# Four stages in one block, and a new order at the head of the second attention

**Profile.** One profiled execution on the slowest core, in us unless ns is written; L12 is line 12 of the kernel. 1 busy time (PEld: TensorE's weight loads), 2 busy tenths in 40 slices (PEclk: granted clock), 3 DMA queues, 4 the chain that ended last, 5 costly groups with the idle time before them and its releaser, 6 DMA issues. The chain is left out here.

```text
span 2467.4 us, 34974 instructions
## 1 busy us (share of the span) xinstructions
PE 2155.6 (87%) x12070; PEld 1811.5 (73%) x12070; DVE 1559.3 (63%) x3147; ACT 1131.9 (46%) x3299; POOL 324.9 (13%) x421
## 2 busy tenths in 40 slices
PE   4999999999899989998899999999998698087742
PEld 4888888888678867886788898888886576066520
DVE  5666666666643455676466466466466788984389
ACT  4665655655422226662445345354453337453333
POOL 1222222222200000000102001011010120010000
PEclk9999999999999998999899999999999799598876
DMA  4100111000031100000111001000000300002000
GB/s 155 44 18 27 44 44 43 18 27 18 26 90 51 51 0 1 0 26 1 61 43 35 27 18 35 27 32 21 18 1 1 128 14 1 0 1 103 3 1 34
DMA packets 25575, 79.34 MB, mean 32 GB/s; under 512 B 3408, under 2 KB 9296, under 8 KB 20048
## 3 DMA queue, kind: packets, MB, share of 16 engines
q1 hardware_dynamic: 25424, 77.31, 9.0%
HBM read 75.20 MB, written 2.10 MB: 31 GB/s over the span
## 5 line engine op out<-in xcount | busy, mean ns | idle before, releaser
L57 PE MATMUL banks<-m_nT_hi,o_wide_hi 128*128 128x256 f32 (+1 forms) x800 | 265.1, 331 | 11.8 <-PEq L94 5.6
L58 PE MATMUL banks<-m_nT_lo,o_wide_hi 128*128 128x256 f32 (+1 forms) x800 | 258.1, 323 | 0.0
L59 PE MATMUL banks<-m_nT_hi,o_wide_lo 128*128 128x256 f32 (+1 forms) x800 | 257.9, 322 | 0.0
L57 PEld LDWEIGHTS banks<-m_nT_hi,o_wide_hi 128*128 128x128 f32 x800 | 151.5, 189 | 28.4 <-issue 6.0
L58 PEld LDWEIGHTS banks<-m_nT_lo,o_wide_hi 128*128 128x128 f32 x800 | 151.9, 190 | 15.1
L59 PEld LDWEIGHTS banks<-m_nT_hi,o_wide_lo 128*128 128x128 f32 x800 | 151.4, 189 | 13.3
L1914 ACT ACTIVATE o_wide_hi<-banks 128x1024 fp32r<-128x1024 f32 x64 | 65.8, 1028 | 142.6 <-PE banks L1785 142.6
L614 ACT ACTIVATE a_probs<-a_probs,a_neg_max 128x128 f32<-128x128 f32 x256 | 99.8, 391 | 55.7 <-DVE a_neg_max L733 55.7
L1886 ACT ACTIVATE a_probs<-banks,a_neg_max 128x256 f32<-128x256 f32 x256 | 117.5, 478 | 9.7 <-DVE a_neg_max L1974 9.7
L2006 DVE TENSOR_TENSOR o_wide_lo<-banks,o_wide_hi 128x1024 fp32r<-128x1024 f32 x64 | 78.3, 1224 | 69.0 <-ACT o_wide_hi L1914 69.0
L57 PE MATMUL banks<-a_w_o_hi,a_oT_hi 128*128 128x512 f32 x288 | 114.5, 398 | 4.0 <-DVE a_oT_lo L1406 2.1
(11 more groups left out here) (461 smaller groups left out, 6413.6 us busy)
## 6 DMA issues: line engine op xcount, KB each, us to landing
o_raw<-in_L_xattn_Wq SPq DMA_DIRECT2D x16, 1024.0 KB, 4.9
o_raw_o<-in_L_xattn_Wo SPq DMA_DIRECT2D x16, 1024.0 KB, 5.0
o_raw<-in_L_ffn_Wgu SPq DMA_DIRECT2D x7, 1024.0 KB, 4.8
o_raw_kv<-in_L_xattn_Wkv SPq DMA_DIRECT2D x12, 512.0 KB, 5.7
f_weights<-in_L_ffn_gate_up SPq DMA_DIRECT2D x22, 256.0 KB, 5.7
f_raw_d<-in_L_ffn_Wd SPq DMA_DIRECT2D x7, 512.0 KB, 3.6
f_weights<-in_L_ffn_down SPq DMA_DIRECT2D x11, 256.0 KB, 3.2
m_x<-in_x SPq DMA_DIRECT2D x1, 2048.0 KB, 8.4
```

What stands on the lines that cost most here:

```text
L57: pe.matmul(out, sh, mh, start=first, stop=False)
L58: pe.matmul(out, sh, ml, start=False, stop=False)
L59: return pe.matmul(out, sl, mh, start=False, stop=last)
```

**Starting point.**

| | before |
|---|---|
| median of three runs | 2471.29 us |
| the profiled execution | 2469.18 us |
| its span | 2467.4 us |
| TensorE busy | 2155.6 us (87%) |
| VectorE busy | 1559.3 us (63%) |
| ScalarE busy | 1131.9 us (46%) |
| GpSimd busy | 324.9 us (13%) |
| granted TensorE clock, mean | 0.941 of 2.4 GHz |
| first seam (attention to feed-forward) | near 666 to 672 us |
| second seam (feed-forward to attention) | near 911 to 920 us |
| third seam (attention to feed-forward) | near 1121 to 1126 us |

**Computes.**

```python
x = x + _L0_xattn_ref(_layernorm(x), ctx_4096, mask, Wq, Wk, Wv, Wo, q_norm_w, k_norm_w)   # 32 heads of 128, keys from the context
x = x + _L0_ffn_ref(_layernorm(x), ln_w, gate_w, up_w, down_w)      # RMS norm, silu(x gate) * (x up), down; inner 1792
x = x + _L1_xattn_ref(_layernorm(x), ctx_4096, ctx_4096, Wq, Wk, Wv, Wo)   # 32 heads of 16, 8 key heads
x = x + _L1_ffn_ref(_layernorm(x), base_W, router_W, lora_A, lora_B)       # base product + top-2 of 8 LoRA experts
```

**Patch.** The first four stages share one block (`joint_block`), closed behind the fourth. Primed semaphores of the second, third and fourth stages are set by SyncE inside the block. The three seams use one set of semaphores, counted on by 8 at each (`next_seam`, `n.base`). The opening gate product goes to bank 1, and the second unit waits for the last addition of the stage before. Weight halves of the second attention are made between the units of the last turn of the feed-forward, those of `w_mid` at the end of the second attention. That attention begins with both halves of V (into banks 0 and 1) and the first half of K, and turns all eight tiles behind them.

```diff
+    def joint_block(self):
+        if self.primed:
+            self.nc.all_engine_barrier()
+        self.M.joint = ExitStack()
+        return self.M.joint.enter_context(self.nc.Block())
...
+def next_seam(n):
+    later = Named()
+    later.stats, later.aggregated, later.pow_step, later.factor_ready = n.stats, n.aggregated, n.pow_step, n.factor_ready
+    later.normed, later.turned, later.hi, later.split = n.normed, n.turned, n.hi, n.split
+    later.steps = n.steps
+    later.base = n.base + NB
+    return later
...
 # attn0_stage
-        block = S.block()
+        block = S.joint_block()
+        M.block = block
+        M.attn0_made = (s.y_made, primed(GROUPS // 2 - 1, UNITS, UNITS))
+        M.attn0_added = (s.y_added, primed(GROUPS // 2 - 1, UNITS, UNITS))
...
 # attn1_weights: hi and lo in three parts each (v, k, q)
...
 # ffn0_stage
-        s.gu_split, s.d_split, s.multiplied, s.y_added = S.sems("gu_split d_split multiplied y_added", primed=True)
-        s.u_made, s.y_made = S.sems("u_made y_made", primed=True)
-        G, U, Y = M.bank[0:2], M.bank[2:4], M.bank[4:8]
+        to_prime = []
+        s.gu_split, s.d_split, s.multiplied, s.y_added = S.sems("gu_split d_split multiplied y_added", by_sync=to_prime)
+        s.u_made, s.y_made = S.sems("u_made y_made", by_sync=to_prime)
+        G, U, Y = (M.bank[1], M.bank[0]), M.bank[2:4], M.bank[4:8]
...
-        block = S.block()
+        block = M.block
...
         def _(sp):
+            for sem in to_prime:
+                sp.sem_inc(sem, 1)
+            sp.wait_ge(*M.attn0_made)
             load_d(sp, 0)
...
                 for u, (c, h) in enumerate(UNITS):
+                    if at_start(i) and u == 1:
+                        pe.wait_ge(*M.attn0_added)
...
                     act.activation(hT[0][:, c, tokens], prod[:, u % 2, :], ACT.Copy).then_inc(s.h_hi, 1)
+                    if i is LAST and u < len(W.hi):
+                        W.hi[u](act)
                 if i is not LAST:
                     hi_gu(i)
-                else:
-                    W.hi(act)
...
                     dve.tensor_tensor(hT[1][:, c, tokens], prod[:, u % 2, :], f32(hT[0][:, c, tokens]),
                                       ALU.subtract).then_inc(s.h_split, 1)
+                    if i is LAST and u < len(W.lo):
+                        W.lo[u](dve)
                 add_y(i, 0)
                 add_y(i, 1)
                 if i is not LAST:
                     lo_gu(i)
-                else:
-                    W.lo(dve)
...
 # ffn1_weights: w_mid lies where the second attention's w_v and w_k lay
+    def hi(act):
+        act.wait_ge(W.mid_loaded, 16)
+        act.activation(W.w_mid[:, :, 0], W.raw_mid, ACT.Copy).then_inc(W.mid_hi, 1)
+
+    def lo(dve):
+        dve.wait_ge(W.mid_hi, 1)
+        dve.tensor_tensor(W.w_mid[:, :, 1], W.raw_mid, f32(W.w_mid[:, :, 0]), ALU.subtract).then_inc(W.mid_split, 1)
...
 # attn1_stage
-        TURNED_X = [M.bank[i] for i in (0, 1, 6, 7)]
+        MADE_V = M.psum[:, 0:2, :]
+        TURNED_X = [M.bank[i] for i in (4, 5, 6, 7, 3, 0, 1, 4)]
...
-        block = S.block()
+        block = M.block
+        M.attn1_made = (s.y_made, primed(LAST, NB, NB))
...
             def turn_x(half):
-                if half:
-                    pe.wait_ge(n.split, 4)
                 for b in range(4 * half, 4 * half + 4):
-                    seam_turn(pe, M, n, b, xn[:, b], TURNED_X[b % 4])
+                    if b in (5, 6):
+                        pe.wait_ge(s.vT_copied, b - 4)
+                    if b == 7:
+                        pe.wait_ge(n.split, n.base + 1)
+                    seam_turn(pe, M, n, b, xn[:, b], TURNED_X[b])
...
-                    last = mm3(pe, PT[:, half, :], part(w_v, slice(None), k),
+                    last = mm3(pe, MADE_V[:, half, :], part(w_v, slice(None), k),
                                part(M.cT, slice(None), k, slice(half * HALF, (half + 1) * HALF)), k == 0, k == KC - 1)
                 last.then_inc(s.v_made, 1)
-                if half == 0:
-                    turn_x(0)
             project_k(0)
+            turn_x(0)
             turn_x(1)
             project_k(1)
+            pe.wait_ge(n.split, n.base + 5)
             project_q(0, 0, (0, 1))
-            pe.wait_ge(n.split, NB)
+            pe.wait_ge(n.split, n.base + NB)
...
             copy_vT(0)
-            for b in range(4):
-                seam_hi(act, M, n, b, TURNED_X[b % 4])
             copy_vT(1)
             act.wait_ge(W.mask_loaded, 16)
             hi_k(0)
+            for b in range(4):
+                seam_hi(act, M, n, b, TURNED_X[b])
             for b in range(4, NB):
-                seam_hi(act, M, n, b, TURNED_X[b % 4])
+                seam_hi(act, M, n, b, TURNED_X[b])
...
             run(act, step)
+            W3.hi(act)
             hi_oT(LAST, NB - 2)
...
-            for b in range(4):
-                seam_lo(dve, M, n, b, TURNED_X[b % 4])
             dve.wait_ge(W.mask_loaded, 16)
             lo_k(0)
-            for b in range(4, NB):
-                seam_lo(dve, M, n, b, TURNED_X[b % 4])
+            for b in range(NB):
+                seam_lo(dve, M, n, b, TURNED_X[b])
...
             for b in range(4):
                 seam_normalise(dve, M, n3, b, xn[:, b])
+            W3.lo(dve)
             lo_oT(LAST, NB - 2)
...
 # ffn1_stage
-        block = S.block()
+        block = M.block
...
-            pe.wait_ge(s.mid_split, 1)
+            pe.wait_ge(W.mid_split, 1)
...
-            act.wait_ge(W.mid_loaded, 16)
-            act.activation(w_mid[:, :, 0], raw_mid, ACT.Copy).then_inc(s.mid_hi, 1)
+            act.wait_ge(*M.attn1_made)
             act.wait_ge(W.base_loaded, 16)
             act.activation(w_base[0][:], raw_base, ACT.Copy).then_inc(s.base_hi, 1)
...
-            dve.wait_ge(s.mid_hi, 1)
-            dve.tensor_tensor(w_mid[:, :, 1], raw_mid, f32(w_mid[:, :, 0]), ALU.subtract).then_inc(s.mid_split, 1)
...
 # program
-                n2 = seam_semaphores(nc, M, "n2")
+                n2 = next_seam(M.n1)
                 ffn0_stage(nc, M, A, ln_w, W, n2)
-                clear_semaphores(nc, M)
-                n3 = seam_semaphores(nc, M, "n3")
-                M.used_semaphores.extend(n3.all)
-                W3 = ffn1_weights(nc, M, A, Scope(nc, M, opening, "w3"), W.arena)
+                n3 = next_seam(n2)
+                W3 = ffn1_weights(nc, M, A, Scope(nc, M, opening, "w3"), W.arena, W.first)
                 attn1_stage(nc, M, A, W, n2, W3, n3)
                 ffn1_stage(nc, M, A, W3, n3)
+                M.joint.close()
                 clear_semaphores(nc, M)
```

More of the change, by code:

```diff
@@ L78, in pair, with sems @@
         return self.sb(name + "_hi", shape, F32R), self.sb(name + "_lo", shape, F32R)
-    def sems(self, names, primed=False):
+    def sems(self, names, primed=False, by_sync=None):
         sems = [self.nc.alloc_semaphore(name=f"{self.prefix}_{n}") for n in names.split()]
         self.M.used_semaphores.extend(sems)
+        if by_sync is not None:
+            by_sync.extend(sems)
         for sem in sems if primed else []:
@@ L282, in _, with seam_semaphores @@
                     act.activation(M.cT[0][:, c, :], raw_ctx[:, c, :], ACT.Copy).then_inc(s.ctx_hi, 1)
-def seam_semaphores(nc, M, prefix):
+def seam_semaphores(nc, M):
     n = Named()
     names = "stats aggregated pow_step factor_ready normed turned hi split"
-    sems = [nc.alloc_semaphore(name=f"{prefix}_{name}") for name in names.split()]
+    sems = [nc.alloc_semaphore(name=f"seam_{name}") for name in names.split()]
     n.stats, n.aggregated, n.pow_step, n.factor_ready, n.normed, n.turned, n.hi, n.split = sems
-    n.all = sems
+    M.used_semaphores.extend(sems)
     n.steps = 0
+    n.base = 0
     return n
+def next_seam(n):
[5 more added lines that the diff above has]
+    return later
 def seam_stats(dve, M, n, b, added, value):
@@ L301, in seam_stats @@
     dve.bn_stats(M.stats[:, b, :], M.x[:, b, :]).then_inc(n.stats, 1)
-    dve.wait_ge(n.stats, b + 1)
+    dve.wait_ge(n.stats, n.base + b + 1)
     dve.bn_aggr(M.mv[:, b, :], M.stats[:, b, :]).then_inc(n.aggregated, 1)
@@ L316, in seam_factors @@
     variance, rstd, sq = M.mv[:, at, 1], M.factor[:, at], M.sq[:, at]
-    pool.wait_ge(n.aggregated, last)
+    pool.wait_ge(n.aggregated, n.base + last)
     step(pool.tensor_scalar(sq, variance, LN_EPS, None, ALU.add))
@@ L330, in seam_normalise @@
 def seam_normalise(dve, M, n, b, xn):
-    dve.wait_ge(n.factor_ready, b + 1)
+    dve.wait_ge(n.factor_ready, n.base + b + 1)
     dve.tensor_scalar(xn, M.x[:, b, :], M.mv[:, b, 0:1], M.factor[:, b:b + 1], ALU.subtract, ALU.mult).then_inc(n.normed, 1)
 def seam_turn(pe, M, n, b, xn, bank):
-    pe.wait_ge(n.normed, b + 1)
+    pe.wait_ge(n.normed, n.base + b + 1)
     for c in range(KC):
@@ L342, in seam_hi @@
 def seam_hi(act, M, n, b, bank):
-    act.wait_ge(n.turned, b + 1)
+    act.wait_ge(n.turned, n.base + b + 1)
```

(62 more changed lines are left out.)

**Forecast.** TensorE was taken to bound these stages, idle only at the seams. Savings of 7.4 + 9.5 + 4.5, about 21.4 us, all reaching the end, gave a forecast of 2450 us, range 2445 to 2456.

**Effect.** Faster: a run takes 0.93% less time than it did.

The kernel after takes 2448.43 us, median of four runs (2445.77 to 2450.62), against 2471.09 us for the kernel before (2469.11 to 2471.49, four runs): ratio 0.9907, 95% interval 0.9894 to 0.9919, or 22.7 us less. The prediction was 2450 us, range 2445 to 2456.

What follows compares the result with a forecast made beforehand.

Steps and rivals of the forecast that it cites:

- the new stall: Head of the second attention: tile 7 waits for a bank that tile 0 frees, some 1.5 us of stall.
- First seam: Into the feed-forward: 5.6 us of waiting go, three slow triples give back 1.8, about 7.4 us gained.
- Second seam: Feed-forward into second attention: first score near 931.5 instead of 941.39, 10 us gained, or 8; 9.5 in the sum.
- both of its cases: Head of the second attention: 10 us gained, or 8 if the stall for tile 7's bank brings half clock.
- Three context products in a row: Head of the second attention: V and K in a row take 8.4 us, by then VectorE has made the normalised tiles.
- The weight halves: End of the feed-forward: VectorE's weight halves, 2.4 us, leave the tail of additions.
- Third seam: Second attention into fourth stage: w_mid ready before, first routed product about 4 us earlier, 4 to 5 us gained in all.
- of the slow stretch perhaps 1 us comes back: Behind the second attention's end: perhaps 1 us of half-clock time regained, since VectorE's normalising, additions and base half then set the pace.
- The price put on VectorE: End of the second attention: making w_mid early costs 0.7 us on VectorE ahead of the last output projections.
- All of it reaches the end: Whole kernel: nothing behind the fourth stage changes, so all of the about 21.4 us saved reaches the end.
- The rival: Second attention: short stalls keep TensorE at half clock, about 50 us of matmul time doubles, 2500 us; slower given 0.02.

**Why the prediction was right, and where it was not.**

**The main cause.** The gain of 22.7 us (2471.09 to 2448.43) is TensorE no longer waiting at three seams for VectorE's and GpSimd's last norm work and for the barrier behind it, and not running at half clock after the first two waits. With one wait for GpSimd's last factor put back at each seam, and block and order kept, the kernel took 2465.49 us: 17.1 us came back, as idle time of 5.1, 5.4 and 3.2 us before TensorE's first product and half clock behind it. The remaining 5.4 us against the kernel before (2470.89 us beside it) are shown less closely. TensorE started 1.22 and 2.39 us behind the last factor at the first two old seams, against 0.29 and 0.14 us with the wait put back in the one block, so the ends of the blocks have some 3.2 us of it. The rest is mixed with the early low half of `w_mid` at the third seam, the moved weight halves and the new stall, which no run takes apart.

**First seam, said 7.4 us.** Measured 7.75. TensorE went straight on, at full clock: the wait of 5.64 us fell away, and the triples behind it take 0.70 us, not 1.28, so that eight of them last 5.60 us instead of 7.56.

**Second seam, said 10 us, 8 if the new stall brought half clock, 9.5 in the sum.** Measured 9.69, from the last down product of the feed-forward to the first score. The stall for tile 7's bank, said to be 1.5 us, took 1.88. It left the clock at full in the trace of the kernel after. In the kernel with only the weight halves moved back, the same 1.88 us wait was followed by half clock and 1.52 us were lost (the prediction said 2), so both of its cases occur. That the trace of the kernel after shows the better one is luck.

**Three context products in a row: both halves of V, then half of K.** The prediction said that the V and K products fill the time in which the sums finish, and that the new order costs a stall. It gave the two no separate account, and there the runs say more. With the old order in the one block, the kernel took 2444.20 us (2441.07 to 2446.31), and its stretch from V product to score was 20.35 us against 21.13. With the new order alone in four blocks it took 2471.40 us, ratio 1.0006 to the kernel before, and that stretch was 1.86 us longer. The order has no part in the gain and costs 0.8 us in its stretch. The first half of V is nearly enough cover: it lasts 2.8 us, and behind it the old order waits only 1.08 us for the normalised tiles. With all eight tiles turned behind K, tile 7 waits 1.88 us for a bank, which comes free with a split that stands behind ScalarE's and VectorE's masked K copies.

**The weight halves, said to take 2.4 us out of the tail of the additions.** They do leave the tail, and with it the last factor comes 1.86 us sooner behind the last down product. But in the one block the tail is off the path: with them put back there the time was 2446.40 us, ratio 0.9902 to before against 0.9907 for the change, and the second K product started at the same distance behind the first V product, 13.92 against 13.91 us.

**Third seam, said 4 to 5 us.** Measured 4.31 to the first routed product. The step that failed inside it is "of the slow stretch perhaps 1 us comes back": nothing did. TensorE idled 2.35 us ahead of the last output projection of the second attention, whose first matmul already took 0.79 us instead of 0.50: the clock was at half before the seam was reached, and the routed products ran at 0.50 from 1104 to 1108 us. Of the old wait of 4.80 us, 0.5 went to that projection at half clock. The price put on VectorE, 0.7 us for the low half of `w_mid`, lengthened TensorE's gap ahead of the last projection only from 2.14 to 2.35 us. The reach to the base product, 18.42 us before (1120.08 to 1138.5), became 14.31 (1102.19 to 1116.5), 4.11 less.

**All of it reaches the end.** It did, with differences of the clock around it. The profiled span is 23.4 us shorter: 21.75 at the seams, 2.51 in the second attention (less of it at half clock), 1.56 elsewhere, less 2.42 before the first seam, where half clock lasted longer. The prediction had no term for these, and they nearly cancel. The change doesn't cause them: the stretch in the second attention took 175.59 us with the new order alone in four blocks, and the one before the first seam 663.75 us in one block with only the weight halves moved back, against 663.27 before. The rival, that short stalls would hold the second attention at half clock and end at 2500 us, did not occur: that stretch took 176.18 us against 178.69.

**What to carry to other kernels.**

At a seam, list what the first product really reads; if it is ready before the norm is, join the blocks so that TensorE meets no engine it doesn't need, and price the wait together with the half clock that follows it (here 5.6 us of waiting were worth 7.75). Give TensorE just as much work that needs nothing as the others take: here 2.8 us left a wait of 1.08, and a longer run of such work bought nothing, since its order put a bank's release behind other copies and cost 1.88. Test the parts of a joint change apart: here the waits that the one block takes away brought 17.1 of the 22.7 us, and the order nothing.

**What the runs showed that was not expected.**

The same short wait does not always have the same clock behind it. TensorE idles 1.41 us ahead of the last output products of the first attention in every one of these kernels. In the kernels before and after and in two of the experiments the triples behind it took 0.7 us; with the weight halves in the tail, and with the order alone, they were slow. The latter's timeline and window:

```profile
663.95 0.80 PE L57 MATMUL banks<-a_w_o_hi,a_oT_hi 128*128 128x512 f32 x1 [1.41 <-DVE a_oT_lo L756]
665.39 0.63 PE L57 MATMUL banks<-a_w_o_hi,a_oT_hi 128*128 128x512 f32 x1
666.67 0.46 PE L57 MATMUL banks<-a_w_o_hi,a_oT_hi 128*128 128x512 f32 x1
```

```profile
663.90:667.00 3.10, 3.06 (x8) 2.43 (x9) 1.19 (x2) 0.00 (x0) 0.25 (x2) 0.53 0.00 0
```

Three triples took 3.49 us (663.95 to 667.44), against 2.17 in the kernel after (665.69 to 667.86), for the same products. The Trainium skill, "TensorE: Matmul & The Clock Gate", section "Part 1: The HAM clock gate (the "warmup" mystery)", says that the count of slow matmuls at the start of one kernel varies between its runs. These traces, of a place inside the kernel, are in line with that and can't show it, since each is the one execution of another kernel. The totals go with the clock too. Of the ten runs with the waiting put back, the fastest (2459.90 us) had a mean granted clock of 0.944 and the slowest (2469.46 us) one of 0.940; of the ten with the order alone, 2468.50 us had 0.942 and 2475.78 us had 0.938. So single places of 1.3 to 2.4 us, as found here, can add up to the spread of 9.6 us, and a difference of a few microseconds between medians of four runs needs a look at the stretch that was changed.

A gap of 1.88 us was followed by half clock in one of the four traces that have it. The gap ahead of the last output projection, 2.33 to 2.36 us in the four kernels with one block, was followed by it in three of them, the kernel after among them, and not in the one with the waiting put back, where that projection's first matmul took 0.50 us.
